# Batched loop-relation graph layer with residual and layer norm: the last two groups' rstd by a ScalarE root and a Newton step, late groups shared out anew, late stores by halves

**Profiler page.** How to read it: one execution, slowest core, us unless ns; L and a number is a source line. 1 busy time by engine, 2 the same in 40 slices (tenths; PEclk the granted TensorE clock), 3 DMA queues, 4 the chain that set the end, 5 groups by cost and what they waited for, 6 DMA issues and landing times.

```text
span 58.7 us, 1300 instructions
## 1 busy us (share of the span) xinstructions
PE 49.4 (84%) x397; PEld 46.9 (80%) x397; DVE 46.4 (79%) x112; ACT 48.8 (83%) x98; POOL 35.8 (61%) x72
## 2 busy tenths in 40 slices
PE   3999999999999999999999999999999994500200
PEld 3475999999999999999999999999999993400000
DVE  0046448399999989998999899999989999999500
ACT  0836889999999989999998999999989969898300
POOL 6300000000029999899989998999999887669300
PEclk9999999999999999999999999999999999975555
DMA  0559999999999999999999995865106600665593
GB/s 0 145 179 296 252 320 299 290 291 290 291 290 293 293 278 285 267 290 316 258 299 338 303 310 156 264 189 152 37 0 179 179 11 0 179 179 165 163 284 108
DMA packets 25663, 12.80 MB, mean 218 GB/s; under 512 B 820, under 2 KB 25656, under 8 KB 25656
## 3 DMA queue, kind: packets, MB, share of 16 engines
q1 hardware_dynamic: 24712, 12.26, 77.6%
q10 hardware_dynamic: 944, 0.46, 2.7%
HBM read 8.52 MB, written 4.19 MB: 216 GB/s over the span
## 4 chain that ended last, share of the span: by engine, by line
PE 72%; DVE 17%; POOL 2%; issue 1%; ACT 1%; DVEq 0%; ACTq 0%; POOLq 0%
PE hg_ps L361 23%; PE sum_ps L376 18%; PE xT_ps L355 11%; PE hg_ps L366 11%; DVE stats L579 5%; PE hg_ps L334 4%; DVE rows L573 4%; DVE vals L568 3%; POOL rstd L290 2%; DVE var_eps L585 1%; ACT gate L486 1%; DVE rows L593 1%; DVE xT_lo L561 1%; PE hg_ps L345 1%; PE sum_ps L385 1%
## 5 line engine op out<-in xcount | busy, mean ns | idle before, releaser
L290 POOL TENSOR_TENSOR rstd<-var_eps,minus_half 128x8 f32<-128x8 f32 (+1 forms) x9 | 13.6, 1510 | 16.4 <-DVE var_eps L585 16.4
L300 POOL TENSOR_SCALAR rows<-rows,rstd,shift 128x128 f32<-128x128 f32 x44 | 19.1, 450 | 0.7
L376 PE MATMUL sum_ps<-vals,mask 128*128 128x128 f32 x128 | 17.0, 275 | 0.7 <-DVE vals L568 0.7
L361 PE MATMUL hg_ps<-wcat_hi,xT_hi 128*128 128x256 f32 x64 | 17.2, 302 | 0.0
L376 PEld LDWEIGHTS sum_ps<-vals,mask 128*128 128x128 f32 x128 | 15.6, 192 | 0.9 <-issue 0.9
L361 PE MATMUL hg_ps<-wcat_lo,xT_hi 128*128 128x256 f32 x64 | 15.8, 281 | 0.0
L478 ACT ACTIVATE hg_ps<-bias_f 128x1024 f32<-128x1024 f32 x15 | 15.6, 1039 | 0.0
L568 DVE TENSOR_TENSOR vals<-hg_ps,gate 128x512 f32<-128x512 f32 x16 | 11.0, 690 | 2.4 <-ACT gate L486 2.1
L561 DVE TENSOR_TENSOR xT_lo<-xT_ps,xT_hi 128x512 fp32r<-128x512 f32 x16 | 10.9, 681 | 2.1 <-ACT xT_hi L472 2.1
L361 PEld LDWEIGHTS hg_ps<-wcat_hi,xT_hi 128*128 128x128 f32 x64 | 12.1, 189 | 0.4 <-issue 0.3
L579 DVE BATCH_NORM_STATS2 stats<-rows 128x6 f32<-128x256 f32 x32 | 12.1, 419 | 0.1
(11 more groups left out here) (41 smaller groups left out, 24.6 us busy)
## 6 DMA issues: line engine op xcount, KB each, us to landing
adj_sb<-in_adj SPq DMA_DIRECT2D x16, 256.0 KB, 5.6
rows<-in_x SPq DMA_DIRECT2D x15, 256.0 KB, 5.5
out<-rows SPq DMA_DIRECT2D x15, 256.0 KB, 2.7
rows<-in_x ACTq DMA_DIRECT2D x1, 256.0 KB, 3.3
out<-rows ACTq DMA_DIRECT2D x1, 128.0 KB, 3.0
out<-rows SPq DMA_DIRECT2D x1, 128.0 KB, 3.3
w_nat<-in_L_gnn_W_loop SPq DMA_DIRECT2D x1, 64.0 KB, 2.0
wg_nat<-in_L_gnn_Wg_loop ACTq DMA_DIRECT2D x1, 64.0 KB, 2.2
```

The lines of the kernel that those rows point to most:

```text
L290: pool.tensor_tensor(of_unit(rstd, g), of_unit(var_eps, g), minus_half[:, 0:2 if g < PAIRED else 1, :], ALU.pow).then_inc(rstd_ready, 1)
L300: ts = pool.tensor_scalar(rows[:, g, b, :], rows[:, g, b, :], rstd[:, g, b:b + 1], shift[:, g, b:b + 1], ALU.mult, ALU.add)
L361: pe.matmul(hg_ps[g % 2][:, b, :, :], xT_hi[:, g % 2, b * N:(b + 1) * N], w[:, :, :], start=False, stop=True, skip_group_check=True)
L376: mm = pe.matmul(sum_ps[g % 2][:, b, :], mask[:, g % MASKS, b, :], vals[:, g % VALS, b, :], start=True, stop=True)
```

**Starting point.**

| | before |
|---|---|
| time, median of 3 runs | 60.94 us (60.92 to 61.07) |
| profiled execution: its own time | 60.53 us |
| profiled execution: span | 58.7 us |
| TensorE busy | 49.4 us (84%) |
| ScalarE busy | 48.8 us (83%) |
| VectorE busy | 46.4 us (79%) |
| GpSimd busy | 35.8 us (61%) |
| DMA | 12.80 MB, mean 218 GB/s |

**Computes.**

```python
h = x @ W_loop.T
g = h @ Wg_loop.T
vals = (h + b_loop) * sigmoid(g + bg_loop)
y = x + relu(einsum('bnm,bmd->bnd', (adj_t == 1), vals))
out = (y - mean(y)) / sqrt(var(y) + 1e-5)        # over the last axis
```

**Change tried.** Groups 14 and 15 become one pair. For it ScalarE takes a square root of variance plus epsilon, straight from the statistics. VectorE takes the reciprocal of that, refines it by one Newton step (square, half product, product) and makes the shift. A one-element Sqrt stands in ScalarE's list behind the last gate. For groups 12 and 13 GpSimd still makes rstd by the power; VectorE makes only the variance ahead of it, and behind it the shift in one operation, and the variance stands behind `make_vals(15)` instead of ahead of it. GpSimd's graphs from group 12 on take mean and rstd, not shift and rstd. The tables are now by group and half, and groups 12 to 15 are stored by halves.

```diff
-PAIRED = 14
+WHOLE_STORES = 12
+SHIFTS = 12
+ROOTS = 14
-NORM_POOL = {10: (0, 1, 2), 11: (), 12: (), 13: (), 14: (), 15: (2,)}
-NORM_ACT = {10: (3,), 11: (0, 1, 2, 3), 12: (0, 1, 2, 3), 13: (0, 1, 2, 3), 15: (3,)}
-NORM_DVE = {14: (0, 1, 2, 3), 15: (0, 1)}
+NORM_POOL = {(11, 0): (), (11, 1): (3,), (12, 0): (0, 1), (12, 1): (), (13, 0): (0, 1), (13, 1): (2,), (14, 0): (),
+             (14, 1): (2,), (15, 0): (), (15, 1): (2,)}
+NORM_ACT = {(11, 0): (0, 1), (11, 1): (2,), (12, 1): (2, 3), (13, 1): (3,), (14, 1): (3,), (15, 1): (3,)}
+NORM_DVE = {(14, 0): (0, 1), (15, 0): (0, 1)}
...
 # SyncE
+            store_half(12, 0)
+            store_half(12, 1)
+            store_half(13, 0)
+            store_half(13, 1)
+            store_half(14, 0)
+            store_half(14, 1)
+            store_half(15, 0)
...
 # GpSimd
             make_rstd(10)
-            normalise(10, norm_pool(10))
+            make_shift(10)
+            normalise(10, 0)
+            normalise(10, 1)
+            normalise(11, 1)
             make_rstd(12)
-            make_rstd(14)
-            make_rstd(15)
-            normalise(15, norm_pool(15))
+            normalise(12, 0)
+            normalise(13, 0)
+            normalise(13, 1)
+            normalise(14, 1)
+            normalise(15, 1)
...
 # ScalarE
             make_mask(LAST)
+            normalise(11, 0, 0)
             make_gate(LAST)
-            for g in (10, 11, 12, 13, 15):
-                normalise(g, norm_act(g))
+            act.activation(warm[:, :], ident[:, 0:1], ACT.Sqrt)
+            normalise(11, 0, 1)
+            normalise(11, 1)
+            normalise(12, 1)
+            normalise(13, 1)
+            act.wait_ge(stats_ready, GROUPS)
+            act.activation(std[:, :, :], stats[:, ROOTS:, :, 2], ACT.Sqrt, bias=EPS,
+                           scale=1.0 / D).then_inc(std_ready, 1)
+            normalise(14, 1)
+            normalise(15, 1)
...
 # VectorE
+            def late_shift(g):
+                dve.wait_ge(rstd_ready, unit(g))
+                dve.scalar_tensor_tensor(out=of_unit(shift, g), in0=of_unit(stats[:, :, :, 1], g), scalar=-1.0,
+                                         in1=of_unit(rstd, g), op0=ALU.mult, op1=ALU.mult).then_inc(shift_ready, 1)
+            def root_to_rstd(g):
+                dve.wait_ge(std_ready, 1)
+                dve.reciprocal(inverse[:, :, :], std[:, :, :]).then_inc(inverse_ready, 1)
+                dve.wait_ge(inverse_ready, 1)
+                dve.tensor_tensor(square[:, :, :], inverse[:, :, :], inverse[:, :, :], ALU.mult).then_inc(square_ready, 1)
+                dve.wait_ge(square_ready, 1)
+                dve.wait_ge(var_ready, unit(g))
+                dve.scalar_tensor_tensor(out=half_product[:, :, :], in0=of_unit(var_eps, g), scalar=-0.5,
+                                         in1=square[:, :, :], op0=ALU.mult, op1=ALU.mult).then_inc(half_ready_late, 1)
+                dve.wait_ge(half_ready_late, 1)
+                dve.scalar_tensor_tensor(out=of_unit(rstd, g), in0=half_product[:, :, :], scalar=1.5,
+                                         in1=inverse[:, :, :], op0=ALU.add, op1=ALU.mult).then_inc(rstd_ready, 1)
...
             measure(13)
-            scale_var(12)
             make_vals(15)
+            late_var(12)
             make_y(14)
             measure(14)
-            scale_var(14)
             make_y(15)
+            late_shift(12)
             measure(15)
-            scale_var(15)
-            normalise(14)
-            normalise(15)
+            late_var(ROOTS)
+            root_to_rstd(ROOTS)
+            late_shift(ROOTS)
+            normalise(14, 0)
+            normalise(15, 0)
```

More of the change, by code:

```diff
@@ L77, in gnn_resnorm_kernel @@
         shift = sb("shift", [128, GROUPS, GB], F32)
+        std = sb("std", [128, 2, GB], F32)
+        inverse = sb("inverse", [128, 2, GB], F32)
+        square = sb("square", [128, 2, GB], F32)
+        half_product = sb("half_product", [128, 2, GB], F32)
         row_steep = sb("row_steep", [128, GROUPS], F32)
@@ L145, in gnn_resnorm_kernel @@
         shift_ready = sem("shift_ready")
+        std_ready = sem("std_ready")
+        inverse_ready = sem("inverse_ready")
+        square_ready = sem("square_ready")
+        half_ready_late = sem("half_ready_late")
         o_pool = sem("o_pool")
@@ L187, in wait_apart, with norm_pool, norm_act, norm_dve @@
             eng.sem_inc(waits_apart, 1)
[L189 to L196, removed]
+        def norm_pool(g, i):
+            return NORM_POOL.get((g, i), (2 * i, 2 * i + 1))
+        def norm_act(g, i):
+            return NORM_ACT.get((g, i), ())
+        def norm_dve(g, i):
+            return NORM_DVE.get((g, i), ())
         def unit(g):
-            return g // 2 + 1 if g < PAIRED else PAIRED // 2 + g - PAIRED + 1
+            return g // 2 + 1
         def of_unit(tile, g):
-            return tile[:, g // 2 * 2:g // 2 * 2 + 2, :] if g < PAIRED else tile[:, g:g + 1, :]
-        def through(of, g):
-            return sum(len(of(j)) > 0 for j in range(g + 1))
+            return tile[:, g // 2 * 2:g // 2 * 2 + 2, :]
+        def through(of, g, i):
+            return sum(len(of(j, h)) > 0 for j in range(g + 1) for h in range(2) if (j, h) <= (g, i))
         def wait_all_stored(eng):
-            eng.wait_ge(stored, 16 * (GROUPS + 1))
+            eng.wait_ge(stored, 16 * (GROUPS + GROUPS - WHOLE_STORES))
         block = ctx.enter_context(nc.Block())
@@ L229, in load_adj, with wait_normalised, store_half @@
                 sp.dma_start(adj_sb[:, g, :, :], adj_g[g]).then_inc(adj_in[g], 16)
-            def store(g, graphs):
-                cut = slice(graphs[0], graphs[-1] + 1)
-                sp.dma_start(out_g[g, :, cut, :], rows[:, g, cut, :]).then_inc(stored, 16)
+            def wait_normalised(eng, g, i):
+                if norm_pool(g, i):
+                    eng.wait_ge(o_pool, through(norm_pool, g, i))
+                if norm_act(g, i):
+                    eng.wait_ge(o_act, through(norm_act, g, i))
+                if norm_dve(g, i):
+                    eng.wait_ge(o_dve, through(norm_dve, g, i))
+            def store_half(g, i):
+                wait_normalised(sp, g, i)
+                sp.dma_start(out_g[g, :, 2 * i:2 * i + 2, :], rows[:, g, 2 * i:2 * i + 2, :]).then_inc(stored, 16)
             sp.wait_ge(w_in, 16)
@@ L240, in _ @@
                 load_adj(g - 2)
[L241 to L248, removed]
+            for g in range(WHOLE_STORES):
+                wait_normalised(sp, g, 0)
+                wait_normalised(sp, g, 1)
+                sp.dma_start(out_g[g], rows[:, g, :, :]).then_inc(stored, 16)
                 if g + AHEAD <= GROUPS:
@@ L252, in _ @@
                     load_x(g + AHEAD + 1)
-            sp.wait_ge(o_dve, through(norm_dve, LAST))
-            store(LAST, range(GB // 2))
+            store_half(12, 0)
[5 more added lines that the diff above has]
+            store_half(15, 0)
             sp.wait_ge(general_ready, 1)
@@ L290, in make_rstd, with make_shift @@
                 pool.tensor_tensor(of_unit(rstd, g), of_unit(var_eps, g),
-                                   minus_half[:, 0:2 if g < PAIRED else 1, :], ALU.pow).then_inc(rstd_ready, 1)
+                                   minus_half[:, :, :], ALU.pow).then_inc(rstd_ready, 1)
+            def make_shift(g):
                 pool.wait_ge(neg_ready, unit(g))
@@ L295, in make_rstd, with normalise @@
                     .then_inc(shift_ready, 1)
[L297 to L303, removed]
+            def normalise(g, i):
+                if g < SHIFTS:
+                    pool.wait_ge(shift_ready, unit(g))
+                else:
+                    pool.wait_ge(rstd_ready, unit(g))
+                for b in norm_pool(g, i):
+                    if g < SHIFTS:
+                        ts = pool.tensor_scalar(rows[:, g, b, :], rows[:, g, b, :], rstd[:, g, b:b + 1],
+                                                shift[:, g, b:b + 1], ALU.mult, ALU.add)
+                    else:
+                        ts = pool.tensor_scalar(rows[:, g, b, :], rows[:, g, b, :], stats[:, g, b, 1:2],
+                                                rstd[:, g, b:b + 1], ALU.subtract, ALU.mult)
+                ts.then_inc(o_pool, 1)
             for g in range(0, 10, 2):
                 make_rstd(g)
-                normalise(g, norm_pool(g))
-                normalise(g + 1, norm_pool(g + 1))
+                make_shift(g)
+                for j in (g, g + 1):
+                    normalise(j, 0)
+                    normalise(j, 1)
             make_rstd(10)
-            normalise(10, norm_pool(10))
+            make_shift(10)
+            normalise(10, 0)
+            normalise(10, 1)
+            normalise(11, 1)
             make_rstd(12)
-            make_rstd(14)
-            make_rstd(15)
-            normalise(15, norm_pool(15))
+            normalise(12, 0)
[3 more added lines that the diff above has]
+            normalise(15, 1)
```

(28 more changed lines are left out.)

**Estimate beforehand.** Stores were taken to bound the end: a last burst of 0.52 MB taking 1.9 us, from 55.7 to 57.5 us, 0.35 us less than 57.85, with the span ending 0.85 later. Forecast 60.65 us, range 60.2 to 61.1.

**Effect.** The kernel now needs 1.9% more time.

The kernel became slower: 62.18 us (median of six executions, 61.83 to 62.49) against 61.09 us for the kernel before, measured beside it. The ratio is 1.0194 with a 95% interval of 1.0156 to 1.0231, so the loss is clear of the noise and lies between 1.6 and 2.3%. The profiled execution took 61.83 us with a span of 59.9 us, where the one before took 60.53 us with 58.7.

The account below looks back on a forecast made before the run.

Parts of the forecast that it names:

- the last burst of stores: End of the kernel: groups 14 and 15 alone, 0.52 MB, stored from 55.7 to 57.5 us, 0.35 us less than 57.85.
- the price of GpSimd's seven late graphs: GpSimd's graphs of groups 12 to 15: no term given; groups 12 and 13 handed over between 52.1 and 53.5 us.
- stores set the end, and a late hand-over moves it: Last stretch: stores, not an engine, set the end; before, 0.79 MB left in one burst from 55.0 to about 57.85 us.
- the root brings rstd no earlier: Groups 14 and 15: ScalarE free about 53.0 us, root 0.25, four operations 0.8, rstd at about 54.0 against 53.95.
- the four VectorE operations: Behind the root for groups 14 and 15: four dependent operations of some 0.2 us each, 0.8 us together.
- ScalarE's change of function: Switch to the root's function: strongest way to be slower, rstd 0.6 us later, about 61.2 us; chance of slower 0.17.
- the gain of the new sharing: Groups 12 and 13 stored by about 55 us, leaving 14 and 15 for the last burst: 0.35 us less.
- The first half of group 14: Start of the last burst: its store issued at about 54.8 us, moving 0.9 later, so the burst starts at 55.7.

**Why the prediction was wrong.**

The prediction was 60.65 us, with the last burst of stores over 0.35 us earlier than before; the kernel took 62.18 us against 61.09, slower by 1.9%. Below, the anchor is the start of VectorE's `vals` of group 15, and the tail is the time from there to the end of the span. The old form of a graph on GpSimd is multiply by rstd, then add a shift.

**The step that failed: the price of GpSimd's seven late graphs.** The prediction had groups 12 and 13 handed over to the stores between 52.1 and 53.5 us. That leaves GpSimd, which has five of their graphs, no more than the 0.45 us a graph of its old form, and the prediction gave these graphs no term and did not name GpSimd as a candidate for the end at all. The change also rewrites the form of these graphs, to subtract the mean and multiply by rstd, and that one took 0.79 us each in the trace after. The five graphs of groups 12 and 13 were done only at 55.50 (the store of the last half of group 13 went out at 55.54), and the two of groups 14 and 15 at 57.06. Behind the anchor the four halves of groups 12 and 13 were to go out from 3.3 to 4.7 us; they went out from 4.22 to 6.63 us, and from 3.52 to 5.04 us with multiply and add in these graphs. The rows to warn of this were not in the trace of before: subtract and multiply ran there on VectorE alone.

**Main cause of the measured loss, shown:** the subtraction in GpSimd's seven late graphs. With only the two operations of these graphs changed to multiply and add, operands and waits as they were (the graphs then hold other values), a graph took 442 ns instead of 787 and the ratio to the kernel before went from 1.0194 (1.0156 to 1.0231) to 1.0003 (0.9966 to 1.004). With addition in place of subtraction, and nothing else, it took 449 ns, and the kernel 60.84 us in one execution. With the old form put back, which computes the reference's result, the kernel took 60.86 us against 61.01. Seven graphs at 0.34 us are 2.4 us more work on GpSimd. Its end moved by about 1.5 us (from 6.7 us behind the anchor with the old form to 8.15 us), and the tail grew by 1.26 us (from 9.73 to 10.99).

The Trainium skill, "GPSIMD Engine Reference", § 4.1, calls one-input elementwise work on GpSimd "roughly line-rate". The trace agrees only in part: a 128 x 128 graph took 0.45 us on GpSimd by multiply and add, and 0.28 us on VectorE by subtract and multiply (1.11 us for four, with the old form back on GpSimd); with the subtraction on GpSimd it took 0.79 us, and the measurement decides.

**Right: stores set the end, and a late hand-over moves it.** The prediction had the end set by when the late groups are handed to the stores. Before, the DMA engines were full from 55 to 57 us; after, they were half busy there (0.44 and 0.57), waiting for GpSimd, and full only in the two microseconds behind 57.

**Right: the root brings rstd no earlier.** The prediction had ScalarE reach the square root for groups 14 and 15 late, behind its graphs of groups 12 and 13, and rstd there at 54.0 us, against 53.95 before. The root started at 52.94, right behind ScalarE's three graphs of groups 12 and 13, and rstd stood at 53.99. The root was priced at an estimated 0.25 us and took 0.23 us to the start of the next operation; the four VectorE operations took 0.17 to 0.20 us each, as priced. The power of 1.10 us was replaced by a chain of 1.05 us that began as late, 4.03 us behind the anchor in both, so it gained nothing by itself.

**Right: ScalarE's change of function costs nothing at the end.** ScalarE has to load a table before its first square root. The load took 1.28 us from 48.83, but the shift for groups 12 and 13 came only at 51.74 and ScalarE had 0.68 us to spare. The change of function was named as the strongest way to be slower, so the warning looked at the wrong engine. The Trainium skill, "ScalarE: Activation LUTs", § What ACT_TABLE_LOAD costs, has a load at about 1283 ns, and the trace agrees. It adds a drain of about 1380 ns, 2.66 us in all; this trace shows 1.29 us from the load's start to the next activation at 50.12, with the load starting 0.01 us behind the gate's end, and the measurement decides.

**Too large: the gain of the new sharing.** The prediction took 0.35 us off the end by having groups 12 and 13 stored before the last burst, so that only groups 14 and 15 are left for it. With the old form back on GpSimd the burst is indeed these two groups (from 56 us on 0.53 MB moved, where 0.52 MB was forecast), but the kernel took 0.15 us less than before, ratio 0.9978 (0.994 to 1.0016), which cannot be told from no change. By the tails the gain is 0.17 us (9.90 to 9.73). Part of the rest is in the sum itself: 0.52 MB at 280 GB/s are 1.9 us, and 1.9 us from 55.7 end at 57.6 and not at 57.5, which leaves a gain of 0.25 to 0.3 us. The first half of group 14 was to be issued at about 54.8 us and went out at 55.11 with the anchor 0.27 us later, so this step held. The burst was not full at first: the DMA share was 0.90 from 56 to 57 us and 0.99 from 57 to 58. For this the trace suggests SyncE: VectorE was done with its half of group 15 at 55.59, but SyncE was still issuing the half of group 14 ahead of it, from 55.58 for 0.44 us, and issued the half of group 15 at 56.08. Halves are twice as many issues at about 0.45 us. That this is what held the gain down was not tested. With multiply and add, and with add and multiply, on the changed kernel's own operands, the tails were 9.6 us, 0.30 us less than before, while the ten executions of the first show no gain (ratio 1.0003); so a few tenths in the tail of single profiled executions are not shown as a gain in time.

**What to carry to other kernels.**

Price an elementwise instruction by engine and by its operations, not by shape alone: on GpSimd, subtract and multiply cost three quarters more than multiply and add, 787 ns against 442 ns, and the page of the profile shows that as two prices for one shape. Where GpSimd needs (y - mean) * rstd, give it rstd and a shift of -mean * rstd made elsewhere; here one VectorE operation of 0.16 us made the shift for eight graphs and saved 0.34 us on each that GpSimd took. By the price of add and multiply, adding a negated mean should do as well; no run here made the negated mean for it. When work is moved from a late engine to an idle one, check when the idle one ends at its own price, since it can become the last.

**What the runs showed of the hardware.**

On GpSimd one `tensor_scalar` of 128 x 128 f32 with two operands of one number per partition took, by the median, 448 ns as multiply, add with operands from two plain tiles, 442 ns as multiply, add and 449 ns as add, multiply with the mean taken out of the statistics, and 787 ns as subtract, multiply. Where the operands lay made a difference of 6 ns.

In each of the three kernels with the quicker graphs, one of the small VectorE operations behind the root took longer than its neighbours of 0.17 to 0.20 us: 0.39 us for the half product with the old form back, 0.30 us for the square with multiply and add, 0.31 us with add and multiply. Each time it ended within about 0.01 us of the end of GpSimd's fifth late graph (54.16 and 54.15, 54.49 and 54.48, 54.11 and 54.10). In the kernel after the change none of these four was long, but the shift behind them took 0.30 us while GpSimd was in the middle of a graph. No run separates what caused it.
